# Splitting the expert weights once, ahead of time, in a two-layer audio tower

### What is the reference?

```python
h = tok(x)                                   # 64 -> 128 channels, conv of 3, 128x128, silu, layer norm
h = h + mamba_both_ways(layernorm(h))        # selective scan, forward and backward
h = h + moe1(layernorm(h))                   # top 1 of 8 experts
h = h + attention(layernorm(h))              # 8 heads, softmax, gates
h = h + moe2(h)                              # its own norm inside, top 2 of 8 experts

def moe2(x):                                 # moe1: no gates, no scale and shift
    t = layernorm(x) * ln_g + ln_b
    vals, idx = top_k(t @ w_r.T + b_r, 2)
    gates = softmax(vals)
    hid = gelu(t @ W1[e] + b1[e])            # 128 -> 512, for the chosen experts e
    return sum(gates * (hid @ W2[e] + b2[e]))  # 512 -> 128
```

### What does the change do?

The tokenizer stage now also fetches all 32 weight matrices (two layers, eight experts, two matrices), splits each into its high and low part on ScalarE and GpSimd through a ring of four buffers, two matrices after each of ScalarE's four steps (the projection's copy, silu, the turned copy, the copies back), and stores the pairs to a scratch tensor in DRAM. Three of its loops (transfers, ScalarE, GpSimd) are written out for that. The expert stages fetch the four split matrices of a tile's expert straight into one of their three slots as soon as the last matmul on that slot is done. The bias of the tile's result is added on VectorE and not on ScalarE. The second layer's scale and shift are applied in its norm, on VectorE, before the rows are scattered, and not on ScalarE in the norm's read-back and in every tile.

```diff
 def stage_tok(nc, a, xln_s, res0_s, wsp):
+        MATS, RING = [(st, e, w) for st in range(2) for e in range(E) for w in range(2)], 4
+        PER = len(MATS) // (B // 2)
+        wraw, whl = m.sb("wraw", [128, RING, HID]), m.sb("whl", [128, RING, 2, HID], F32R)
...
         def _(sp):
-            with sp.Fori(0, B // 2 - 1) as i:
...
+            def load_raw(n):
+                st, e, w = MATS[n]
+                src = a[f"f{st}_W12"][e][:, w]
+                sp.dma_start(wraw[:, n % RING], src).then_inc(raw_loaded[n % RING], 16)
+            for n in range(RING):
+                load_raw(n)
+            for i in range(B // 2):
...
+                for n in range(PER * i, PER * i + PER):
+                    st, e, w = MATS[n]
+                    sp.wait_ge(wlo_ready, n + 1)
+                    sp.dma_start(wsp[st][e][:, 2 * w:2 * w + 2], whl[:, n % RING].bitcast(F32)).then_inc(split_stored[n % RING], 16)
+                    if n + RING < len(MATS):
+                        load_raw(n + RING)
...
         def _(act_e):
-            for i in in_pairs(act_e):
+            def split_w(i, part):
+                for n in range(PER * i + 2 * part, PER * i + 2 * part + 2):
+                    act_e.wait_ge(raw_loaded[n % RING], 16 * (n // RING) + 16)
+                    if n >= RING:
+                        act_e.wait_ge(split_stored[n % RING], 16 * (n // RING))
+                    nc.scalar.activation(whl[:, n % RING, 0], wraw[:, n % RING], ACT.Copy).then_inc(whi_ready, 1)
+            for i in range(B // 2):
...
+                split_w(i, 0)
...
         def _(pool):
-            for i in in_pairs(pool):
+            def split_w(i, part):
+                for n in range(PER * i + 2 * part, PER * i + 2 * part + 2):
+                    pool.wait_ge(whi_ready, n + 1)
+                    nc.gpsimd.tensor_tensor(whl[:, n % RING, 1], wraw[:, n % RING], whl[:, n % RING, 0], ALU.subtract).then_inc(wlo_ready, 1)
+            for i in range(B // 2):
+                split_w(i, 0)
+                split_w(i, 1)
                 for r in range(2):
                     for s in range(2):
                         pool.wait_ge(var_ready, 4 * i + 2 * r + s + 1)
                         nc.gpsimd.tensor_tensor(rstd[:, s, r], var_eps[:, s, r], mhalf[:], ALU.pow).then_inc(rstd_ready, 1)
+                    split_w(i, 2 + r)
...
             def last_apply(b):
-                ln_apply(nc, xn[:, b, 0, :, 0:D], x, mv[:, b, r], rstd[:, b, r]).then_inc(xn_ready, 1)
+                ins = ln_apply(nc, xn[:, b, 0, :, 0:D], x, mv[:, b, r], rstd[:, b, r])
+                if affine is not None:
+                    wide = [T, NT, D]
+                    step(ins)
+                    step(nc.vector.tensor_tensor(xn[:, b, 0, :, 0:D], xn[:, b, 0, :, 0:D], gamma[:].unsqueeze(1).to_broadcast(wide), ALU.mult))
+                    ins = nc.vector.tensor_tensor(xn[:, b, 0, :, 0:D], xn[:, b, 0, :, 0:D], beta[:].unsqueeze(1).to_broadcast(wide), ALU.add)
+                ins.then_inc(xn_ready, 1)
...
-def stage_moe(nc, a, stage, top, xs_s, y_s, tab, scatter):
+def stage_moe(nc, a, stage, top, wsp, xs_s, y_s, tab, scatter):
...
                 if i >= WB:
-                    sp.wait_ge(wlo_ready, 2 * (i - WB) + 2)
-                sp.dma_start(wraw[:, i % WB], a[p + "W12"][bass.ds(e, 1)].rearrange("o p q c -> (o p) q c")).then_inc(w_loaded[i % WB], 16)
+                    sp.wait_ge(down_done, J * (i - WB) + J)
+                sp.dma_start(w[:, i % WB].bitcast(F32), wsp[bass.ds(e, 1)].rearrange("o p q c -> (o p) q c")).then_inc(w_loaded[i % WB], 16)
...
             def up_layer(u):
                 if j == 0:
-                    pe.wait_ge(wlo_ready, 2 * i + 1)
+                    pe.wait_ge(w_loaded[i % WB], 16 * (i // WB) + 16)
...
         def _(act):
-            def split_w(i, s):
...
-                nc.scalar.activation(w[:, i % WB, 2 * s], wraw[:, i % WB, s], ACT.Copy).then_inc(whi_ready, 1)
             def take_x(i):
-                if top == 2:
...
-                    nc.scalar.activation(xa[:], xp[:], ACT.Identity, scale=vec[:, 0:1], bias=vec[:, 1:2]).then_inc(xa_ready, 1)
...
-            def take_y(i):
...
-                nc.scalar.activation(yT[:, i % 2], y[i % 2][:], ACT.Identity, bias=bias[:, i % 4, J:J + 1]).then_inc(yT_ready, 1)
         def _(dve):
+            def take_y(i):
+                dve.wait_ge(b_loaded[i % 4], 16 * (i // 4) + 16)
+                dve.wait_ge(down_done, J * i + J)
+                if i >= 2:
+                    dve.wait_ge(y_turned, i - 1)
+                nc.vector.tensor_scalar(yT[:, i % 2], y[i % 2][:], bias[:, i % 4, J:J + 1], None, ALU.add).then_inc(yT_ready, 1)
...
         def _(pool):
-            def split_w(i, s):
-                pool.wait_ge(whi_ready, 2 * i + s + 1)
-                nc.gpsimd.tensor_tensor(w[:, i % WB, 2 * s + 1], wraw[:, i % WB, s], w[:, i % WB, 2 * s], ALU.subtract).then_inc(wlo_ready, 1)
```

More of the change, by code:

```diff
@@ L162, in ln_apply, with stage_tok @@
     return ins
-def stage_tok(nc, a, xln_s, res0_s):
+def stage_tok(nc, a, xln_s, res0_s, wsp):
     with ExitStack() as ctx:
@@ L198, in stage_tok @@
         dve_step, stored = m.sem("dve_step"), m.sem("stored")
+        raw_loaded, split_stored = [m.sem(f"raw_loaded{s}") for s in range(RING)], [m.sem(f"split_stored{s}") for s in range(RING)]
+        whi_ready, wlo_ready = m.sem("whi_ready"), m.sem("wlo_ready")
         N_W = 8
@@ L210, in _ @@
                 sp.dma_start(x[:, s], a["x"][s]).then_inc(x_loaded[s], 16)
-            with sp.Fori(0, B // 2 - 1) as i:
-                for s in range(2):
-                    sp.wait_ge(proj_done, 2 * i + s + 1)
-                    sp.dma_start(x[:, s], a["x"][2 * i + s + 2]).then_inc(x_loaded[s], 16)
+            def load_raw(n):
[5 more added lines that the diff above has]
+            for i in range(B // 2):
+                for s in range(2):
+                    if i < B // 2 - 1:
+                        sp.wait_ge(proj_done, 2 * i + s + 1)
+                        sp.dma_start(x[:, s], a["x"][2 * i + s + 2]).then_inc(x_loaded[s], 16)
+                for n in range(PER * i, PER * i + PER):
[4 more added lines that the diff above has]
+                        load_raw(n + RING)
+            for s in range(RING):
+                sp.wait_ge(split_stored[s], 16 * len(MATS) // RING)
         @block.tensor
@@ L272, in _ @@
                                          ACT.Copy).then_inc(xt_ready, 1)
+                split_w(i, 2)
                 for s in range(2):
@@ L279, in _ @@
                     nc.scalar.activation(bwd[:, s], backward(fwd[:, s]), ACT.Copy).then_inc(out_ready, 1)
+                split_w(i, 3)
                 for s in range(2):
@@ L853, in stage_norm @@
         p = "f0_" if top == 1 else "f1_"
+        scale = affine or (mixed is not None and (a["attn_ln_g"], a["attn_ln_b"]))
         APPLY = 2
@@ L859, in stage_norm @@
         spare = m.sb("spare", [T, 1])
-        vec = m.sb("vec", [D, 2])
         gamma, beta = m.sb("gamma", [T, D]), m.sb("beta", [T, D])
@@ L912, in stage_norm @@
         sent = m.adopt(scatter[0:1])[0] if top else None
-        N_W = (4 if affine is not None else 2 if mixed is not None else 0) + (2 if top == 1 else 0)
+        N_W = 2 * bool(scale) + 2 * (top > 0)
         def tiles(ap):
@@ L994, in _ @@
         def _(act):
[L995 to L1000, removed]
+            if scale:
+                act.dma_start(gamma[:], rows(scale[0], T)).then_inc(w_loaded, 16)
+                act.dma_start(beta[:], rows(scale[1], T)).then_inc(w_loaded, 16)
             if top:
@@ L1032, in read_back @@
                     act.wait_ge(xT_stored[b % 2], 16 * (b // 2))
[L1033 to L1038, removed]
+                nc.scalar.activation(split(xT[:, b % 2]), halves(pb), ACT.Copy).then_inc(xT_ready, 1)
                 if xT_s is not None:
@@ L1281, in stage_moe @@
         w = m.sb("w", [128, WB, 4, HID], F32R)
-        wraw = m.sb("wraw", [128, WB, 2, HID])
         bias = m.sb("bias", [128, 4, J + 1])
@@ L1285, in stage_moe @@
         ident = m.sb("ident", [128, 128])
-        vec = m.sb("vec", [D, 2])
-        xa = m.sb("xa", [D, TS])
         xh = m.sb("xh", [D, 2, 2, TS], F32R)
@@ L1296, in stage_moe @@
         xp, yp = m.ps("xp", (128, 512)), m.ps("yp", (128, 512))
-        s_loaded, ident_made = m.sem("s_loaded"), m.sem("ident_made")
+        ident_made = m.sem("ident_made")
         w_loaded = [m.sem(f"w_loaded{s}") for s in range(WB)]
-        whi_ready, wlo_ready = m.sem("whi_ready"), m.sem("wlo_ready")
         b_loaded = [m.sem(f"b_loaded{s}") for s in range(4)]
         x_loaded = [m.sem(f"x_loaded{s}") for s in range(4)]
-        x_turned, xa_ready, xhi_ready, xlo_ready = m.sem("x_turned"), m.sem("xa_ready"), m.sem("xhi_ready"), m.sem("xlo_ready")
+        x_turned, xhi_ready, xlo_ready = m.sem("x_turned"), m.sem("xhi_ready"), m.sem("xlo_ready")
```

(52 more changed lines are left out.)

### What did one profiled run look like?

One profiled execution on the slowest core, in us unless ns is written; L12 is line 12 of the kernel. 1 busy time (PEld: TensorE's weight loads), 2 busy tenths in 40 slices (PEclk: granted clock), 3 DMA queues, 4 the chain that ended last, 5 costly groups with the idle time before them and its releaser, 6 DMA issues. The chain is left out here.

```text
span 4436.4 us, 57084 instructions
## 1 busy us (share of the span) xinstructions
PE 3239.1 (73%) x13088; PEld 2134.9 (48%) x13088; DVE 3233.8 (73%) x6833; ACT 2337.3 (53%) x4455; POOL 2626.2 (59%) x2935
## 2 busy tenths in 40 slices
PE   3288888888888888733741799989989999314773
PEld 2133344444344343223530477877877788313553
DVE  4489999999999999874532487877877888642554
ACT  2154555555555555312630487777777778104663
POOL 1155555555555555555641788778778776374553
PEclk6688998999899999855875799999999999657886
DMA  1233333333233333232213000000000000222223
GB/s 58 69 97 102 93 108 103 95 99 99 92 92 109 106 99 94 82 107 72 91 58 110 4 5 8 12 5 8 12 6 8 12 1 8 57 50 81 87 91 141
DMA packets 210587, 291.88 MB, mean 66 GB/s; under 512 B 30707, under 2 KB 162483, under 8 KB 210260
## 3 DMA queue, kind: packets, MB, share of 16 engines
q1 hardware_dynamic: 140684, 187.14, 14.8%
q10 hardware_dynamic: 51656, 82.52, 5.1%
q0 software_dynamic: 17920, 18.79, 1.5%
HBM read 183.42 MB, written 108.68 MB: 66 GB/s over the span
## 5 line engine op out<-in xcount | busy, mean ns | idle before, releaser
L744 POOL TENSOR_TENSOR mb_dbu<-mb_du,mb_bb 128x375 f32<-128x375 f32 x1024 | 934.3, 915 | 734.7 <-DVE mb_hs L825 632.7
L593 PE MATMUL mb_py<-mb_hc,mb_ident 128*128 128x375 f32 x2048 | 948.7, 568 | 227.3 <-DVE mb_hc L817 118.9
L706 ACT ACTIVATE mb_da<-mb_dt,mb_a_neg 128x375 f32<-128x375 f32 x1024 | 585.6, 575 | 650.5 <-DVE mb_hs L825 626.1
L593 PEld LDWEIGHTS mb_py<-mb_hc,mb_ident 128*128 128x128 f32 x2048 | 377.0, 210 | 540.0 <-DVE mb_hc L817 341.6
L2055 POOL TENSOR_TENSOR at_pr<-at_pr,at_gs 125x750 f32<-125x750 f32 x384 | 551.8, 1437 | 30.1
L817 DVE TENSOR_TENSOR mb_hc<-mb_hs,mb_cb 128x375 f32<-128x375 f32 x1024 | 534.0, 523 | 48.8 <-PE mb_cb L582 48.1
L825 DVE TENSOR_TENSOR_SCAN mb_hs<-mb_da,mb_hs,mb_dbu 128x375 f32<-128x375 f32 x512 | 507.3, 991 | 46.5 <-ACT mb_da L706 46.0
L825 DVE TENSOR_TENSOR_SCAN mb_hs<-mb_da,mb_dbu 128x375 f32<-128x375 f32 x512 | 474.6, 929 | 18.2 <-issue 11.7
L1974 DVE TENSOR_REDUCE at_mx<-at_sc 125x1 f32<-125x750 f32 x384 | 357.7, 931 | 154.4 <-PE at_sc L1760 153.7
L1966 DVE TENSOR_TENSOR at_plo<-at_pt,at_phi 125x375 fp32r<-125x375 f32 x768 | 383.9, 541 | 71.7 <-ACT at_phi L1861 65.8
L1457 DVE TENSOR_TENSOR f_lo<-f_raw,f_hi 128x512 fp32r<-128x512 f32 x200 | 220.3, 1101 | 255.8 <-ACT f_hi L1423 254.6
(11 more groups left out here) (240 smaller groups left out, 6215.2 us busy)
## 6 DMA issues: line engine op xcount, KB each, us to landing
mb_bb<-brow SPq DMA_DIRECT2D x128, 750.0 KB, 5.1
xs<-mb_zero ACTq DMA_DIRECT2D x32, 1560.0 KB, 6.2
f_wraw<-in_f_W SPq DMA_DIRECT2D x50, 512.0 KB, 3.6
f_xr<-xs SPq DMA_DIRECT2D x50, 260.0 KB, 2.7
n_h<-h SPq DMA_DIRECT2D x24, 375.0 KB
h<-n_h ACTq DMA_DIRECT2D x24, 375.0 KB
mb_xs<-xln SPq DMA_DIRECT2D x16, 375.0 KB, 5.6
mix<-mb_ost ACTq DMA_DIRECT2D x32, 187.5 KB, 1.9
```

The lines of the kernel that those rows point to most:

```text
L593: nc.tensor.matmul(py[:, c, 0:H], ident[:], hc[:, j % 4], start=(n == 0), stop=(n == D_STATE - 1)).then_inc(summed, 1)
L706: nc.scalar.activation(da[:, j % 2, 0:H], dt[:, d, c, k * H:(k + 1) * H], ACT.Exp, scale=a_neg[:, d, c, n:n + 1]).then_inc(da_ready, 1)
L744: nc.gpsimd.tensor_tensor(dbu[:, j % 4], du[:, d, c, k * H:(k + 1) * H], bb[:, g % 4, n % BN], ALU.mult).then_inc(dbu_ready, 1)
```

### How fast was the old version?

| | before |
|---|---|
| time, median of 3 runs | 4443.49 us (4432.95 to 4445.76) |
| the profiled execution's own time | 4438.1 us |
| its span in the profile | 4436.4 us |
| busy in the span: TensorE, VectorE, ScalarE, GpSimd | 73%, 73%, 53%, 59% |
| mean granted TensorE clock | 0.844 of full speed |
| fetches of raw expert weights | 50 of 512 KB |

### What happened to the run time?

Faster: a run takes 3.6% less time than it did.

The changed kernel takes 4277.25 us (median of 4 runs, 4274.06 to 4280.22), against 4439.22 us for the kernel before beside it: a ratio of 0.9635, 95% interval 0.9616 to 0.9654. The profiled execution took 4280.21 us, its span is 4278.3 us.

What follows compares the result with a forecast made beforehand. The prediction took the chain of GpSimd scatter, weight split and first matmuls to bound the expert tiles, with TensorE next. 4443 - 200 + 29 = 4272 us, given as 4270 us, range 4215 to 4335 us.

Steps and rivals of the forecast that it cites:

- What set an expert tile: Expert tiles: the chain GpSimd scatter, weight split, first matmuls sets the time, 11.13 us between tiles' first matmuls.
- What the prediction made of VectorE: Expert tiles: GpSimd's weight subtraction stretches a VectorE subtraction to 2.90 us, ending half a microsecond after GpSimd's.
- The tile after: Changed expert tile: TensorE bounds it, four units 5.6 us plus transposes about 1.5 us, estimated 7.2 us, taken as 7.4 us.
- The gain of both expert layers: Both expert stages: 50 tiles from 11.3 to 7.4 us, 195 us less, about 3 us at either head: 200 us less.
- The fetch of twice the weights: Expert stages: 1,024 KB of weights a tile land in at most 7.2 us, a slot free six units ahead: no wait.
- The way to a slower kernel: Expert tiles: 1,540 KB at the single fetch's speed take 10.8 us, gain 25 us, kernel about 4465 us; slower given 0.04.
- The tokenizer: Tokenizer stage: 32 GpSimd subtractions, 41 us, mostly hold up VectorE's two-operand operations, some hidden or given back by unrolling: +25 us.
- The norm of the second layer: Last norm: scale and shift on VectorE, behind a scatter that GpSimd bounds: +4 us.

### Why was the prediction right?

The kernel was expected to take 4270 us, within 4215 to 4335 us, and took 4277 us. The cause was the one named: GpSimd's weight subtraction, behind its scatter and ahead of the next tile's first matmuls. The expert parts gave the 200 us expected of them; what the change costs elsewhere was put at 29 us and measured 44.6 us. The steps, one by one.

**What set an expert tile.** The prediction named the chain from GpSimd's scatter over its weight subtraction to the next tile's first matmuls. That is the main cause of the measured gain. What the prediction did not say is that the chain is closed: the scatter in its turn waits for a result that TensorE turns only behind those first matmuls. In the trace of the kernel before, one round is 1.35 us (subtraction to first matmuls), 4.57 us (matmuls, turned result, copy) and 5.23 us (scatter), 11.15 us in all; GpSimd is idle for 3.4 us of it and TensorE waits 2.4 to 2.8 us. Three runs show that it is this, and not the amount of work. With nothing changed in the kernel before but GpSimd's order, the subtraction for the first matmuls ahead of the scatter, a tile fell from 11.15 to 7.88 us and the kernel from 4438 to 4287 us. With two subtractions a tile put back behind the scatter in the changed kernel, and awaited, a tile took 11.88 us and the kernel 4473 us, although ScalarE stayed free of the split. With two such subtractions there but awaited by nobody, the kernel took 4279 us.

**What the prediction made of VectorE.** It told of VectorE's subtraction being held up beside GpSimd's (2.90 us, where 0.69 us is usual) in the same breath as the chain. The hold-up is real, but no run shows a cost of it in the expert stages: with GpSimd's order alone changed it was there at 2.92 us a tile, and 157 us of the 200 us were gained all the same, with ScalarE busy 98% of the time. The Trainium skill, page "SBUF — State Buffer", section "Who interferes with whom", says that a VectorE instruction with two inputs in SBUF contends with a GpSimd instruction that reads SBUF. The trace agrees: the 2.90 us operation ends 0.56 us after GpSimd's pair.

**The tile after.** Expected 7.4 us, with TensorE as the bound, from four units at 1.39 us and two groups of transposes at 1.5 us (7.1 us by these terms, given as 7.2 us and rounded up); measured 7.42 us, with units at 1.40 us and TensorE busy 90%. Of this 0.73 us is a wait for the result bias on VectorE, which the estimate did not have, and about 1.1 us is left for the transposes. The transposes put too high and the rounding covered the wait: here the number is better than its reasons. The granted clock rose from a mean of 0.83 to 1.00 in these stages, where the waits of 2.4 to 2.8 us were gone; it was 1.00 too with the order alone changed, and 0.85 to 0.87 with the awaited subtractions put back. So a part of the old round was the clock: behind TensorE's wait, from 4201 to 4204 us, it was granted at 0.60, between the levels of 1.2 and 2.4 GHz, and the turn of a result took 1.06 us, against 0.66 us in the changed kernel. The units had been read from a stretch without such a wait, so this was in the estimate.

**The gain of both expert layers.** Expected 200 us, measured 200.1 us (73.8 and 126.3 us). The agreement is closer than its terms. The sum took a tile of the kernel before at 11.3 us, where the trace gives 11.13 us, and so 3.9 us gained a tile, 195 us, and 3 us at each stage's head. In the traces the time from a stage's start to its first matmuls fell from 11.2 to 7.7 us and from 14.4 to 7.1 us, 10.8 us and not 6 us; the norm behind the first layer's experts gave 2.5 us; about 187 us are left for the tiles, 3.7 us each.

**The fetch of twice the weights.** Expected not to be waited for. It landed in 5.1 us (at most 7.2 us was estimated), and TensorE waited for it only at the head of each stage, 1.8 and 1.7 us; the transfer engines were busy 64% of the stretch. The way to a slower kernel, transfers that move no faster than one fetch alone had (512 KB in 3.6 us, 146 GB/s), did not come about: the stage moved 208 GB/s, against 87 GB/s before.

**The tokenizer.** Expected +25 us, measured +34.2 us: with the norm below, this is the term that was mis-sized. It was put down to GpSimd's subtractions holding up VectorE. They did: with these cut to 16 of 512 columns for 28 of 32 matrices, VectorE's product with gamma fell from 1435 to 958 ns, its time before, and the arithmetic of the stage from 153.3 to 138.1 us, 15.2 us less. Before the change it was 132.2 us; the rest, 5.9 us, was not taken apart, and ScalarE's 32 added copies, 18.3 us of work, may be in it. What was not seen is the other 12.9 us, in the gaps in which ScalarE issues a pair's stores before it begins the next pair: 44.3 us before, 57.2 us after, and 61.3 us with the short subtractions, so that the stage as a whole fell only from 224.2 to 213.6 us. One store that ScalarE took 4.23 us to issue took 7.96 us, while the transfer engines went from 0.15 to 0.61 of their time. That the added transfers make the gaps longer is argued from the traces, not shown by a run. So the one reason given was sized too high and the other was missing, and that +25 us came as near as 9 us is in part luck.

**The norm of the second layer.** Expected +4 us, measured +10.4 us. The prediction took the stage to be bound by GpSimd's scatter alone, but the scatter begins with the first rows that VectorE has finished. Its first and last transfers, before and after (stages begin at 3801.3 and 3759.6 us):

```profile
3854.41 1.30 POOL L1244 DMA_INDIRECT xs<-n_xn,n_slot  x1 [0.22 <-issue]
...
4013.80 1.19 POOL L1244 DMA_INDIRECT xs<-n_xn,n_slot  x1 [0.30 <-issue]
```

```profile
3819.47 1.29 POOL L1285 DMA_INDIRECT xs<-n_xn,n_slot  x1 [0.22 <-issue]
...
3982.51 1.19 POOL L1285 DMA_INDIRECT xs<-n_xn,n_slot  x1 [0.30 <-issue]
```

The scatter began 53.1 us into the stage before and 59.9 us after, 6.8 us later, and ran 163.0 us and not 159.4 us. The scatter's times are from its first start to its last. In VectorE's order three sequences are scaled and shifted before the first is scattered, so their two operations of 0.96 us each, 5.8 us in all, add up ahead of it.

**What the change is worth beside its cause.** The changed kernel and the kernel before in the new order differ by 10 us in their medians (4277 and 4287 us, ratios whose intervals touch), and in the two traced executions hardly at all (spans of 4278.3 and 4276.6 us). Splitting once makes the two expert parts shorter still (528.8 us against 572.1 us with the new order alone, where ScalarE is busy 98% of the stretch: 43 us), and the tokenizer and the norm give 44.6 us back. Nearly the whole gain was open to a change of two lines.

### What carries over to other kernels?

When every engine of a stage idles a little and none is near its limit, look for a circle: follow one wait back through what the releasing engine did before it, until the chain comes back to the engine that waits; the sum of that round is the period. Such a circle is cut where one engine's order puts work that is ready behind work that has to wait, and trying the other order first costs two lines and shows how much of the gain the larger change can claim. Work moved into an earlier stage is paid for there, and its transfers are a part of the price that is easily left out: here 12.9 of 34.2 us lay in the gaps with that stage's own stores.

### What was not expected of the hardware?

The engine that issues a store was held by it for longer when more was under way: ScalarE took 7.96 us to issue one store of 375 KB in the tokenizer, against 4.23 us for the same store in the kernel before, and 8.31 us with most of GpSimd's subtractions gone. In the changed kernel the SP queue was issuing transfers of its own during 5.4 of those 7.96 us, and in the kernel before it issued none during the 4.23 us; whether its issues or the transfers themselves hold ScalarE was not tested. And a GpSimd subtraction of two 128 by 512 operands took 1.26 us where the operands were two tiles, also with zeros as one of them, but 1.02 us where both were the same tile of zeros.
